# Filler matmuls in PE's waits, bank waits put first, and a new order of jobs in a post-norm decoder block

## The chip, the cores and the metric

The kernel runs on all 8 cores of one Trainium2 chip, each on its own 256 rows, without any exchange between the cores. The metric is the device time of the slowest core in microseconds. The median of the kernel before is 188.43 us over three runs (188.23 to 189.04). Engines are called PE (matmul), DVE (vector), ACT (scalar), POOL and SP (issue of DMAs) as in the profile.

## The reference, cut to what matters

Input x is 32 x 64 rows of 256; every core takes 256 rows, that is two tiles of 128 rows, called 0 and 1. Three sublayers follow each other, each as x = layernorm(x + sublayer(x)):

```python
# 1. Hopfield attention, 8 heads of 128, memory of 256 rows
xi = layernorm(x) @ Wq.T;  K, V = layernorm(memory) @ Wk.T, @ Wv.T
for _ in range(3):
    scores = (xi @ K.T) * exp(log_beta)
    w = entmax15(scores)            # square(clip(s/2 - tau, 0)), sums to 1
    xi = w @ V
out = xi @ Wo.T
# 2. latent cross-attention, 16 heads, context 64 x 64 per batch row
q = x @ Wq.T @ w_kc_q @ W_qr;  k = rope(ctx) @ W_kr
out = softmax(q @ k.T) @ rope(ctx) @ w_kc_kv.T @ Wo.T
# 3. dense
out = x @ (weight * scale).T + bias
```

## The kernel before, in words

All matmuls are fp32. The block is written by hand as five queues. Each engine has threads of stages: `p` prepares weights, `0` and `1` are the attention of the two tiles, `t` and `u` are what follows for tile 0 and tile 1, `f` is a check of convergence at the end. The constant `TURNS` holds one string for each engine; each letter says whose next stage the engine issues, so the strings are the order of work, and within a thread the order never changes. An engine waits in its queue at each stage until the semaphores of that stage are there.

**Thread p.** `JOBS` numbers the weight jobs of PE, each of which fills one PSUM bank and is then copied out by ACT or DVE (`prep_out`): mem_t, x_t, then k0, q0 to k3, q3, v0 to v3, kv_t (all from the two normalised inputs), and then, in two halves, b0, b1, n0, n1, m0, a0, a1 and b2, b3, n2, n3, m1, a2, a3. These last ones fold the weights of the second sublayer: n multiplies W_qr and W_kr, m multiplies kcq with the copied n, a multiplies xwq with the copied m, b multiplies xwo and kckv. The jobs n, m and a stream 64 columns a matmul, the b jobs 256. Late p jobs alternate between banks 6 and 7. Copies of the n, m, a and b jobs are ACT's. SP loads the second halves of xwo, kcq and xwq when b1, m0 and a1 are done.

**Threads 0 and 1.** For each step s of three: `scores` (four pairs of heads, two matmuls each, banks 0 to 3), then on DVE `top` and `low`, a bound from the eight largest scores; on ACT `spread`, which takes the scores out of PSUM; three evaluations of Newton steps for tau (`resid` on ACT and DVE, `moments` and `solve` on DVE); `weights` (pairs 0 to 2 on DVE, pair 3 on ACT); on PE `turn`, four transposes for each pair (banks 4, 5), `square` on ACT, on PE `xi` (four matmuls a pair, banks 4, 5), and `move_xi` on ACT. The next step's scores of a pair wait for its move_xi.

**Threads t and u.** `project` in four parts, one for each pair of heads, residual and norm (DVE with one POOL operation), `turn_x`, `queries` 0 and 1, `scores_lat`, softmax in two halves (`shift`, `sum`, `normalise` on DVE, `exp` on ACT, one normalise on POOL), `turn_probs` 0 and 1, `contexts`, `project_lat`, residual and norm, `turn_dense`, `dense`, residual and norm, store. Copies between them are split between ACT (half 0) and DVE (half 1).

In the order before, PE works in the middle third as follows: m0, a0, a1, b2; tile 0's turns and xi of step 1; its scores of step 2 with b3 in between; tile 1's turns with n2 and n3 in between, its xi and scores; m1, a2, a3; tile 0's turns of step 2. On DVE the tops of tile 1 in step 2 come after three of tile 0's four moments of evaluation 1.

`bank_free` (in `pe_program`) makes PE wait until the reader of the bank's last content is done. `attend`, `later` and `prepare` there issue a job. In most of them the waits for operands stand ahead of the wait for the bank.

Of the kernel before, what the change touches and what calls it, by code (L numbers as in the profile page):

```python
# [7 lines left out]
P = 128  # L8
# [42 lines left out]
LATENT_BANKS = ((6, 7), (0, 1))  # L51
# [44 lines left out]
class Plan:  # L96
# [87 lines left out]
    def slots(self):  # L184

        found, scores, turns = {}, 0, 0
        for c, what in self.order("PE"):
# [13 lines left out]
    "PE": "ppppp0ppppp000ppp111p1ppppp000000000001101111111111pppp0000000000p0011p1p111111111ppp000000t00tt111t"  # L201
           "111u1t1uttuutuuuttuttuuufuttuu",
    "DVE": "pppppp0pp0000p001000100010100100001010101010101010000p0010101001000111111111111111111111010100000000"
           "0010101010100001010101010101010000010100100100011111111111111101110110110010000000000000010111010000"
           "01011010101010101010100100011111111111111111111111tttuutttttutfutuuuuututufututu",
    "ACT": "ppppppppp0000ppp0001111pp00011100000110100011111001100p1p1000111p1000p11100000010110pp01p110000111p1"
           "00101p111p1000p111000p0010110001111111t1t1uttuttuuuutu",
    "POOL": "p0pp10p101tfututututu",
# [48 lines left out]
def decoder_kernel(nc, ins, out):  # L257
    with ExitStack() as ctx:
# [66 lines left out]
        norm_var, norm_std, norm_rstd = (sb(n, [P, 2 * TILES]) for n in ("norm_var", "norm_std", "norm_rstd"))  # L325
        row_stats, row_mv = sb("row_stats", [P, TILES, 6]), sb("row_mv", [P, TILES, 2])
# [48 lines left out]
        flag_step, arrived = sem("flag_step"), sem("arrived")  # L375
# [11 lines left out]
        def programs(plan, w):  # L387
# [446 lines left out]
            def pool_program(pool):  # L834
# [75 lines left out]
            def pe_program(pe):  # L910
# [30 lines left out]

                def attend(j, what):
# [3 lines left out]
                    if stage == "scores":  # L946
                        if s == 0 and plan.fast:
                            emptied_of(pe, "k", k)
                            emptied_of(pe, "q", k)
                        bank_free(bank, str(j), what)  # L950
# [6 lines left out]
                    elif stage == "turn":  # L957
                        bank_free(bank, str(j), what)
                        for h in heads:
# [6 lines left out]
                    elif stage == "xi":  # L966
                        if plan.fast and s == 0:
                            for i in range(2):
                                emptied_of(pe, "v", 2 * (k // 2) + i)
                        bank_free(bank, str(j), what)  # L970
# [8 lines left out]
                def later(c, what):  # L979
# [3 lines left out]
                    if stage == "project":  # L983
                        if q == 0:
                            bank_free(one, c, what)
                            if plan.fast:
                                pe.wait_ge(ld_wo, 16)
                        pe.wait_ge(*xi_there(j, STEPS - 1, q))
# [5 lines left out]
                    elif stage == "turn_x":  # L994
                        pe.wait_ge(w.row_step[j], ROW["norm", 0, 0])
                        bank_free(one, c, what)
                        for t in range(CT):
                            ins_ = transpose(chunks(j)[:, t, :], row[:, j, P * t:P * (t + 1)], ident)
                    elif stage == "queries":
                        pe.wait_ge(*lat_there(j, "x_out"))  # L1000
                        if plan.fast:
# [7 lines left out]
                    elif stage == "scores_lat":  # L1009
                        for half in range(2):  # L1010
                            pe.wait_ge(*lat_there(j, "queries_out", half))
                        if plan.fast:
                            emptied_of(pe, "kv_t", 0)
                        bank_free(one, c, what)
                        bank_free(two, c, what)
# [5 lines left out]
                    elif stage == "turn_probs":  # L1021
                        if q:
# [3 lines left out]
                        bank_free(LATENT_BANKS[j][q], c, what)  # L1026
# [3 lines left out]
                    elif stage == "contexts":  # L1030
                        for half in range(2):
                            pe.wait_ge(*lat_there(j, "probs_out", half))
                        bank_free(one, c, what)
                        bank_free(two, c, what)
# [229 lines left out]
```

## Time and profile before

| | |
|---|---|
| median of three runs | 188.43 us |
| profiled execution, slowest core (3) | span 186.9 us |
| spans of all cores | 183.4 to 186.9 us |
| mean granted clock of core 3 | 0.865 |
| PE busy | 147.7 us, 79% |
| DVE busy | 132.6 us, 71% |
| ACT busy | 97.3 us, 52% |
| chain that ended last | PE 57%, DVE 21%, ACT 11%, issue 5% |

The profile is one execution; its time is its span, from the first to the last instruction of the slowest core, and what lies around it is the 1.5 us by which the median is longer. A record of PE is one pass: an fp32 matmul leaves two records, an fp32 transpose one. The granted clock is 1.00 for 2.4 GHz and 0.50 for 1.2 GHz. Lines of the timelines merge neighbours of one kind, and the number in brackets at their end is the idle time ahead of them, with the engine that ended it. Timelines, windows and chain are of core 3 where no other core is named.

### The profile page before, as it was taken

How to read it: one execution, taken by the hardware profiler on the slowest of the kernel's cores; microseconds unless marked ns; L12 is line 12 of the kernel's file. 1: busy time of each engine (PE TensorE's matmuls, PEld its weight loads, DVE VectorE, ACT ScalarE, POOL GpSimd, SP SyncE). 2: the span in 40 equal slices, each digit the busy share in tenths (PEclk: the TensorE clock that was granted, in tenths of full speed). 3: DMA queues.
4: the chain of work that ended last, by engine and by line, in shares of the span. 5: the costliest groups of instructions: out<-in, count | busy, mean ns of one | idle time of the engine just before them, and what ended most of it. 6: DMA issues, size and time to landing. Idle time of an engine off the chain costs nothing.

```text
span 186.9 us, 3161 instructions; the slowest of 8 cores (183.4 to 186.9 us)
## 1 busy us (share of the span) xinstructions
PE 147.7 (79%) x995; PEld 126.1 (67%) x995; DVE 132.6 (71%) x437; ACT 97.3 (52%) x226; POOL 15.7 (8%) x50
## 2 busy tenths in 40 slices
PE   0299999527789896998989998999999397968420
PEld 0178867326678896977868997979898295846210
DVE  1504369999989699999788899998302867861750
ACT  3440227795885949685858948896511223210000
POOL 2000017000000300000000000000100120210510
PEclk9999999955599999558999995589999969987955
DMA  4899999460000001416000000000000000000001
GB/s 96 149 394 311 318 311 219 140 188 0 0 0 4 0 5 25 144 44 181 0 5 0 2 4 0 0 0 4 0 2 4 0 0 4 0 0 0 5 21 48
DMA packets 3269, 12.26 MB, mean 66 GB/s; under 512 B 368, under 2 KB 1136, under 8 KB 2416
## 3 DMA queue, kind: packets, MB, share of 16 engines
q1 hardware_dynamic: 3248, 12.00, 22.4%
q8 instruction: 11, 0.18, 0.4%
q14 instruction: 10, 0.08, 0.2%
HBM read 11.74 MB, written 0.26 MB: 64 GB/s over the span
## 4 chain that ended last, share of the span: by engine, by line
PE 57%; DVE 21%; ACT 11%; issue 5%; DMA 2%; POOL 1%; SPq 0%; ACTq 0%; DVEq 0%
PE banks L973 8%; PE banks L1129 8%; DVE moments L675 7%; PE banks L961 6%; PE banks L953 5%; PE banks L1049 5%; PE banks L1007 5%; DVE top L643 4%; PE banks L1092 4%; PE banks L990 4%; ACT resid L562 3%; ACT resid L569 3%; PE banks L1085 2%; DMA x<-x_dram 2%; ACT weights_t L578 2%
## 5 line engine op out<-in xcount | busy, mean ns | idle before, releaser
L675 DVE BATCH_NORM_STATS2 moments<-resid 128x6 f32<-128x512 f32 x72 | 47.6, 695 | 4.8 <-ACT resid L569 2.1
L569 ACT ACTIVATE resid<-resid,neg_u 128x256 f32<-128x256 f32 x84 | 35.5, 497 | 9.5 <-DVE neg_u L709 5.9
L973 PE MATMUL banks<-weights_t,v 128*128 128x128 f32 x192 | 24.1, 279 | 1.9 <-ACT weights_t L578 1.2
L973 PEld LDWEIGHTS banks<-weights_t,v 128*128 128x128 f32 x192 | 22.7, 191 | 3.5 <-ACT weights_t L578 2.2
L562 ACT ACTIVATE resid<-banks,neg_low 128x256 f32<-128x256 f32 x48 | 18.4, 483 | 6.0 <-DVE neg_low L661 6.0
L643 DVE MAX8 top<-banks 128x8 f32<-128x256 f32 x48 | 18.0, 419 | 2.6 <-PE banks L953 2.3
L961 PE MATMUL banks<-consts,resid 128*128 128x128 f32 x96 | 16.5, 322 | 3.5 <-DVE resid L667 2.9
L961 PEld LDWEIGHTS banks<-consts,resid 128*128 128x128 f32 x96 | 13.4, 169 | 6.9 <-DVE resid L667 4.3
L667 DVE TENSOR_SCALAR resid<-resid,neg_u 128x256 f32<-128x256 f32 x60 | 17.5, 346 | 0.2
L578 ACT ACTIVATE weights_t<-banks 128x512 f32<-128x512 f32 x24 | 13.7, 600 | 7.5 <-PE banks L961 7.4
L1129 PE MATMUL banks<-wk,xwq 128*128 128x64 f32 x64 | 14.1, 422 | 2.7 <-ACT wk L440 2.7
L1129 PEld LDWEIGHTS banks<-wk,xwq 128*128 128x128 f32 x64 | 13.8, 332 | 2.9 <-issue 2.9
L953 PE MATMUL banks<-k_t,xi_t 128*128 128x256 f32 x64 | 14.9, 381 | 0.0
L953 PEld LDWEIGHTS banks<-k_t,xi_t 128*128 128x128 f32 x64 | 11.7, 190 | 1.7 <-issue 0.4
L1111 PE MATMUL banks<-wkr,wqr 64*96 64x64 f32 x64 | 7.9, 307 | 5.2 <-ACT latent_o L440 5.2
L1111 PEld LDWEIGHTS banks<-wkr,wqr 64*96 64x96 f32 x64 | 7.5, 218 | 6.0 <-issue 6.0
L582 ACT ACTIVATE xi_t<-banks 128x256 f32<-128x256 f32 x24 | 9.1, 382 | 4.1 <-PE banks L973 4.1
L1049 PE MATMUL banks<-latent_o,resid 128*128 128x256 f32 x32 | 9.1, 447 | 1.7 <-ACT resid L604 1.7
L1007 PE MATMUL banks<-row_t,latent_q 128*128 128x128 f32 x64 | 9.2, 313 | 1.1 <-ACT row_t L590 1.1
L1007 PEld LDWEIGHTS banks<-row_t,latent_q 128*128 128x128 f32 x64 | 9.0, 227 | 1.4 <-issue 1.3
L840 POOL TENSOR_TENSOR span<-top,neg_low 128x8 f32<-128x8 f32 x6 | 1.2, 208 | 100.0 <-DVE neg_low L661 100.0
L1049 PEld LDWEIGHTS banks<-latent_o,resid 128*128 128x128 f32 x32 | 7.1, 226 | 3.5 <-issue 2.3
(120 smaller groups left out, 205.4 us busy)
## 6 DMA issues: line engine op xcount, KB each, us to landing
xwo<-xwo_dram SPq DMA_DIRECT2D x2, 1024.0 KB, 10.2
xwq<-xwq_dram SPq DMA_DIRECT2D x2, 1024.0 KB, 15.1
kcq<-kcq_dram SPq DMA_DIRECT2D x2, 768.0 KB, 13.5
wo<-wo_dram SPq DMA_DIRECT2D x1, 1024.0 KB, 11.7
wq<-wq_dram SPq DMA_DIRECT2D x1, 768.0 KB, 9.7
wqr<-wqr_dram SPq DMA_DIRECT2D x1, 768.0 KB, 15.6
wv<-wv_dram SPq DMA_DIRECT2D x1, 512.0 KB, 10.5
kckv<-kckv_dram SPq DMA_DIRECT2D x1, 512.0 KB, 15.2
```

Source lines behind the costliest of these rows:

```text
L562: ins_ = nc.scalar.activation(by_head(resid0, j)[:, h, :], bank[:, h % 2, :], ACT.Relu, bias=neg_low[:, j, h:h + 1])._wait_ge(w.bound_step ...
L569: ins_ = nc.scalar.activation(by_head(resid, j)[:, h, :], by_head(resid0, j)[:, h, :], ACT.Relu, bias=neg_u[:, j, h:h + 1])._wait_ge(w.sol ...
L578: nc.scalar.activation(weights_t[:, j, 2 * k:2 * k + 2, :], halves(slots[str(j), ("turn", s, 0, k)]), ACT.Square)._wait_ge(w.weights_turne ...
L643: ins_ = nc.vector.max(top[:, j, h, :], bank[:, h % 2, :])._wait_ge(w.scores_ready[j], pair_count(s, k))
L667: ins_ = nc.vector.tensor_scalar(by_head(resid, j)[:, h, :], by_head(resid0, j)[:, h, :], neg_u[:, j, h:h + 1], 0.0, ALU.add, ALU.max)._wa ...
L675: ins_ = nc.vector.bn_stats(moments[:, j, 2 * k:2 * k + 2, :].rearrange("p h m -> p (h m)"), r.rearrange("p h n -> p n h"))._wait_ge(there ...
L953: ins_ = matmul(halves(bank)[:, h % 2, :], query, k_t[:, h, :], start=True, stop=True)
L961: ins_ = transpose(quarters(bank)[:, 2 * (h % 2) + t, :], by_head(resid, j)[:, h, P * t:P * (t + 1)], ident)
L973: ins_ = matmul(quarters(bank)[:, h % 2, :], v[:, t, P * h:P * (h + 1)], weights_t[:, j, h, P * t:P * (t + 1)], start=(t == 0), stop=(t == ...
L1007: ins_ = matmul(chunks(j)[:, g, :], latent_q[:, t, P * g:P * (g + 1)], row_t[:, j, t, :], start=(t == 0), stop=(t == CT - 1))
L1049: ins_ = matmul(banks[:, one, 0:HID], lat_c_t[j][:, g, :], latent_o[:, g, :], start=(g == 0), stop=(g == CHUNKS - 1))
L1129: ins_ = matmul(bank[:, at:at + XD], xwq[:, h % XHALF, P * c:P * (c + 1)], m_sb[:, h, :], start=True, stop=True)
```

## The change: what it does

1. `keep_warm` issues filler matmuls ahead of eight of PE's jobs, 56 in all, 128x128 by 128x128 in fp32, from a constant tile `idle` into the bank that the job is about to overwrite. `WARM` holds their counts: 12 before mem_t, 3 before a0 (job 20), 19 before a2 (job 27), 1 before tile 0's first turn of step 0, 7 before tile 0's first turn of step 2, 3 and 7 before turn_probs 0 of t and u, 4 before turn_dense of t. They stand behind the wait for the bank and ahead of the wait for the operands. Before mem_t PE waits for POOL's memset of the tile.
2. In every job the wait for the bank comes first. queries 1 no longer repeats the wait for the a jobs.
3. The strings of `TURNS` are new for PE, DVE, ACT and POOL. What moves on PE: n1 from ahead of tile 0's turns of step 0 to behind tile 1's first xi of step 0; tile 0's scores of step 1 all come before tile 1's turns; b3, n2 and n3 come right behind b2, ahead of tile 0's turns of step 1; t.project 3 comes ahead of tile 1's turns of step 2; u.project 1, 2 and 3 come ahead of t.queries; u.scores_lat comes ahead of t.turn_probs, u.turn_probs 0 ahead of t.contexts; t.project_lat comes after u.contexts; the matmul of the check comes after t.dense.
   On ACT: v0's copy comes ahead of tile 0's first spreads, v2, kv_t, b0 and b1 later than before; in step 1 the copies of a0 (ahead of tile 0's last residual), a1, b2 and b3 come ahead of tile 1's residuals of evaluation 1; m1's copy comes behind tile 1's last spread.
   On DVE: tile 1's tops of step 1 come two moments later, those of step 2 four earlier, between tile 0's solve operations; tile 0's weights of steps 0 and 1 each come behind one or two more moments of tile 1; the check's last part comes at the very end.
   On POOL: both rotates come ahead of the first limit, ffn_scale and the check's part later.

```diff
 TURNS = {
-    "PE": "ppppp0ppppp000ppp111p1ppppp000000000001101111111111pppp0000000000p0011p1p111111111ppp000000t00tt111t"
-           "111u1t1uttuutuuuttuttuuufuttuu",
+    "PE": "ppppp0ppppp000ppp111p1pppp00000000000011111p1111111ppppppp000000000000111111111111ppp0000000t0ttt111"
+           "11111utuuuttutuuuttutuututtfuu",
...
+WARM = {
+    ("p", "prep", 27, 0): 19, ("p", "prep", 0, 0): 12, ("p", "prep", 20, 0): 3, ("u", "turn_probs", 0, 0): 7,
+    ("0", "turn", 2, 0): 7, ("t", "turn_dense", 0, 0): 4, ("t", "turn_probs", 0, 0): 3, ("0", "turn", 0, 0): 1,
+}
...
+        idle = sb("idle", [P, P])
...
+                        nc.gpsimd.memset(idle[:, :], 0.0078125).then_inc(idle_ready, 1)
...
+                def keep_warm(bank, c, what):
+
+                    if plan.fast:
+                        for _ in range(WARM.get((c, what[0], what[1], what[3]), 0)):
+                            matmul(banks[:, bank, 0:P], idle[:, :], idle[:, :], start=True, stop=True)
...
                     elif stage == "turn_probs":
+                        bank_free(LATENT_BANKS[j][q], c, what)
+                        keep_warm(LATENT_BANKS[j][q], c, what)
                         if q:
                             pe.wait_ge(w.row_step[j], ROW["normalise", 0, q])
                         else:
                             pe.wait_ge(w.row_pool[j], POOLED["normalise", 0, q])
-                        bank_free(LATENT_BANKS[j][q], c, what)
...
                     bank_free(number, "p", what)
+                    keep_warm(number, "p", what)
                     if kind == "mem_t":
...
+                if plan.fast:
+                    pe.wait_ge(idle_ready, 1)
                 for c, what in plan.order("PE"):
```

## Rows read from the trace of the kernel before

**Rows 1.** The page: span, PE in its first part, granted clock in 40 slices.

```profile
span 186.9 us, 3161 instructions; the slowest of 8 cores (183.4 to 186.9 us)
...
PE 147.7 (79%) x995; PEld 126.1 (67%) x995; DVE 132.6 (71%) x437; ACT 97.3 (52%) x226; POOL 15.7 (8%) x50
...
PEclk9999999955599999558999995589999969987955
```

**Rows 2.** Windows of PE: stretch, its length, busy us (records), granted clock, DMA share, GB/s.

```profile
74.90:85.10 10.20, 10.12 (x46) 0.50 0.40 110
...
112.50:122.60 10.10, 9.30 (x43) 0.50 0.00 0
```

**Rows 3.** Timeline of PE: start us, us, engine, line, tiles, records, idle before.

```profile
40.75 4.77 PE L1111 MATMUL banks<-wkr,wqr 64*96 64x64 f32 x32 [5.25 <-ACT latent_o L440]
...
74.98 7.06 PE L1129 MATMUL banks<-wk,xwq 128*128 128x64 f32 x32 [1.82 <-ACT wk L440]
...
81.97 1.98 PE L1137 MATMUL banks<-xwo,kckv 128*64 128x256 f32 x8
...
85.78 1.17 PE L961 MATMUL banks<-consts,resid 128*128 128x128 f32 x8 [0.23 <-ACT weights_t L578]
...
92.73 1.08 PE L1137 MATMUL banks<-xwo,kckv 128*64 128x256 f32 x8
...
97.36 1.57 PE L1111 MATMUL banks<-wkr,wqr 64*96 64x64 f32 x16
...
108.72 3.68 PE L1120 MATMUL banks<-wq,kcq 96*128 96x64 f32 x32
...
113.30 7.06 PE L1129 MATMUL banks<-wk,xwq 128*128 128x64 f32 x32 [0.89 <-ACT wk L440]
...
120.15 3.33 PE L961 MATMUL banks<-consts,resid 128*128 128x128 f32 x16
```

**Rows 4.** Windows of PE, core 1: the a2 and a3 stretch.

```profile
113.30:120.30 7.00, 5.47 (x35) 0.64 0.00 0
```

**Rows 5.** Windows of PE: the xi and the m1 stretch.

```profile
101.62:105.43 3.81, 3.81 (x33) 1.00 0.00 0
108.72:112.30 3.58, 3.58 (x33) 1.00 0.02 5
```

**Rows 6.** Timeline of DVE: the weights of tiles 0, 0 and 1.

```profile
82.52 1.65 DVE L667 TENSOR_SCALAR resid<-resid,neg_u 128x256 f32<-128x256 f32 x6
...
119.28 1.65 DVE L667 TENSOR_SCALAR resid<-resid,neg_u 128x256 f32<-128x256 f32 x6
...
129.03 1.67 DVE L667 TENSOR_SCALAR resid<-resid,neg_u 128x256 f32<-128x256 f32 x6
```

**Rows 7.** Timeline of PE: the last third.

```profile
130.06 1.04 PE L961 MATMUL banks<-consts,resid 128*128 128x128 f32 x8
...
147.55 0.41 PE L998 MATMUL banks<-consts,row 128*128 128x128 f32 x2 [2.15 <-DVE row L767]
...
149.06 5.44 PE L1007 MATMUL banks<-row_t,latent_q 128*128 128x128 f32 x32 [1.09 <-ACT row_t L590]
...
177.03 1.84 PE L1062 MATMUL banks<-ffn_wt,row_t 128*128 128x256 f32 x4 [0.78 <-ACT row_t L607]
```

**Rows 8.** Tile wk on PE: records, ns min/median/max, first and last start.

```profile
L1085 PE MATMUL banks<-mem_t,wk x16: 379/379/765, 10.0 to 21.3; 128*128 128x256 f32 x16
```

**Rows 9.** Timeline of ACT: the residuals of both tiles in step 1.

```profile
80.81 3.30 ACT L569 ACTIVATE resid<-resid,neg_u 128x256 f32<-128x256 f32 x8 [0.78 <-DVE neg_u L709]
```

**Rows 10.** Windows of DVE: two stretches of the softmax, and 88 to 99.

```profile
147.20:152.50 5.30, 5.07 (x10) 0.76 0.00 0
154.50:166.60 12.10, 9.86 (x22) 1.00 0.01 1
88.00:99.00 11.00, 8.66 (x29) 1.00 0.01 3
```

**Rows 11.** Windows of all engines: busy us and counts of PE, PEld, DVE, ACT, POOL.

```profile
130.06:144.25 14.19, 13.85 (x104) 12.74 (x102) 3.37 (x12) 4.58 (x10) 0.79 (x2) 1.00 0.01 2
```

More of the change, by code:

```diff
@@ L946, in attend @@
                     if stage == "scores":
+                        bank_free(bank, str(j), what)
+                        keep_warm(bank, str(j), what)
                         if s == 0 and plan.fast:
@@ L958, in attend @@
                         bank_free(bank, str(j), what)
+                        keep_warm(bank, str(j), what)
                         for h in heads:
@@ L966, in attend @@
                     elif stage == "xi":
+                        bank_free(bank, str(j), what)
                         if plan.fast and s == 0:
@@ L969, in attend @@
                                 emptied_of(pe, "v", 2 * (k // 2) + i)
-                        bank_free(bank, str(j), what)
+                        keep_warm(bank, str(j), what)
                         for h in heads:
@@ L987, in later @@
                                 pe.wait_ge(ld_wo, 16)
+                            keep_warm(one, c, what)
                         pe.wait_ge(*xi_there(j, STEPS - 1, q))
@@ L994, in later @@
                     elif stage == "turn_x":
+                        bank_free(one, c, what)
+                        keep_warm(one, c, what)
                         pe.wait_ge(w.row_step[j], ROW["norm", 0, 0])
-                        bank_free(one, c, what)
                         for t in range(CT):
@@ L1009, in later @@
                     elif stage == "scores_lat":
+                        bank_free(one, c, what)
+                        bank_free(two, c, what)
+                        if plan.fast:
+                            emptied_of(pe, "kv_t", 0)
+                        keep_warm(one, c, what)
                         for half in range(2):
                             pe.wait_ge(*lat_there(j, "queries_out", half))
[L1012 to L1015, printed above, removed]
                         for g in range(CHUNKS):
@@ L1030, in later @@
                     elif stage == "contexts":
+                        bank_free(one, c, what)
+                        bank_free(two, c, what)
+                        keep_warm(one, c, what)
                         for half in range(2):
                             pe.wait_ge(*lat_there(j, "probs_out", half))
-                        bank_free(one, c, what)
-                        bank_free(two, c, what)
                         for b in range(2):
@@ L1041, in later @@
                     elif stage == "project_lat":
+                        bank_free(one, c, what)
                         if plan.fast:
@@ L1044, in later @@
                                 emptied_of(pe, "b", i)
-                        bank_free(one, c, what)
+                        keep_warm(one, c, what)
                         for g in range(CHUNKS):
```

31 lines of the change are left out of this document (17 added, 14 removed).

## The prediction

> **What bounds the kernel now.** I read the page first, then the windows cut at the edges of the granted clock, then the timelines of PE, DVE and ACT, then the chain of waits. PE is busy 147.7 of 186.9 us, but the clock row shows four dips [rows 1]. Cut at those dips, PE runs at half clock (1.2 of 2.4 GHz) for 10.2 us from 74.9 and for 10.1 us from 112.5, and is busy 10.12 and 9.30 us of them [rows 2]. So a good part of PE's busy time is the price of the clock, and the change goes after that. The reader is to see next what runs in these stretches. From 74.98 it is a0, a1 (7.06 us for 32 records), from 113.30 a2, a3 (7.06 us again) [rows 3]. The core with the highest clock from 113.3 to 120.3 has 0.64; the other seven have 0.50 to 0.56 [rows 4].
>
> Is idleness what lets the clock fall? From 108.72 to 112.30 PE is busy 3.58 of 3.58 us, with m1, and the clock falls at 112.4 all the same, although the PE had been full with xi at 101.62 and held full speed [rows 5]. m1 has as many records as xi in the same time, but each streams 64 columns [rows 3], not 128. m, a and n all are such narrow jobs. I read this as: narrow jobs lower the clock even back to back, and waits are the smaller cause.
>
> What ends last before 130 us is DVE as much as PE: tile 0's weights of step 1 come at 82.52, those of step 2 at 119.28, tile 1's at 129.03 [rows 6]. PE starts tile 0's step-2 transposes at 120.15 and tile 1's at 130.06 [rows 3, 7], each about 1 us behind DVE. A warm a2, a3 alone would therefore give only that 1 us. From 130.06 on it is PE, then a ladder of short steps between PE, DVE and ACT until u.dense ends at 178.9 [rows 7] and DVE normalises the last rows.
>
> **The change, part by part.** Prices: a dummy is a 128x128 fp32 matmul, two records as in xi, where 32 records take 3.81 us [rows 5]: 0.24 us warm. At half clock 16 transposes, one record each, take 3.33 us [rows 3]: 0.42 us a dummy. The 56 cost 13 us warm and 23 us cold if nothing hides them.
>
> *Start (12 dummies).* PE has nothing until 8.2 us, so they are free, and so are the memset and PE's wait for it. Yet the slowest record of the k jobs takes 765 ns against 379 in the middle [rows 8], and it is in k0, the first: PE starts slow. Upper end: k0's four records and x_t and q0, together 2.1. Lower end 0, if the pause between the dummies and 8.2 lets the clock go, or the loads that q0 waits for come no earlier. I take 1.0 us gained, passed on to DVE, which is fed by PE up to 28 us.
>
> *New order, step 0.* n1 leaves the front of tile 0's transposes (it and n0 took 4.77 us from 40.75 [rows 3]) and comes into tile 1's xi, and costs 1.5 us there (n2 took 1.57 [rows 3]). DVE is the bound there, so the first move gives nothing; the second puts m0 back by 1.5, but a0 began 1.8 us after m0 ended, behind four spreads of ACT. I put a0 at 74.5 instead of 74.98. The bank waits put first cost nothing: the banks' readers are done before the data are.
>
> *b3, n2, n3 ahead of tile 0's step-1 transposes.* Before, PE ended these at 86.95. Now a0, a1, b2, b3, n2, n3 all stand ahead. The 3 dummies (0.7 us) in front of a0 only bridge ACT's copy of m0 and stand between narrow jobs, so I hold a0, a1 cold: 7.0, then b2, b3 (1.98 cold, 1.08 warm [rows 3]) 3.5, n2, n3 (1.57 warm, 2.39 cold each) 3.6, the 16 transposes 2.4: end at 91.0 to 91.3, 4.3 us later. Warm all through it would be 3.7 + 2.2 + 3.1 + 1.9: 85.4, 1.5 earlier. ACT makes it worse: its queue now has the copies of a1, b2, b3 ahead of tile 1's residual, which began right after 80.81 [rows 9]; DVE's queue has tile 1's moments ahead of tile 0's weights. With b3 ending at 85.0 the weights come near 88 instead of 82.5, hidden by PE's n3. DVE's idle time from 88 to 99 is only 2.3 us (8.66 of 11.00 busy [rows 10]); it cannot swallow this. b3, n2, n3 are gone from 92.73 to 101, which returns 4.2 us to PE: step-2 scores of tile 0 end 3.0 late, m1 at 111.7, 0.7 early. Tile 0's step-2 weights, behind tile 1's tops, I put at 121.7, 2.4 late; tile 1's at 131.4.
>
> *19 dummies ahead of a2, 7 behind a3.* 111.7 plus the 19. Ends: 4.5 warm and 8.0 cold; I take 6.0, since the clock has just fallen when they start and a dense run raised it elsewhere. a2, a3: 3.7 to 7.06, I take 4.2, as they start warm. The 7: 1.7 to 2.9, I take 2.0. Transposes 2.4. That is 126.3, then xi and four projects, 3.8 + 3.5 and a 0.2 us wait: 133.8 against 130.06. Call this lateness d = 3.7.
>
> *The end.* From tile 1's transposes, PE did 13.85 us of work up to 144.25 [rows 11], with t.project 3 and both t.queries (32 records, 3.6 us) ahead of u.project's last parts. Both are now out of the way, so u.project ends at 139.8 + d, and t.queries hides u's norm: the 2.15 and 1.09 us waits [rows 7] around 147.55 go, and u.queries no longer runs at half clock (5.44 us [rows 7], 3.7 warm). Tile t's softmax can start at 145.6 + d instead of 147.2. What is late next is DVE: 5.07 and 9.86 us busy in the two stretches of the softmax [rows 10], less 1.5 that belongs to the norm, plus 1.5 of hand-overs: 15 us, so the last contexts end at 160.9 + d. Two project_lat of 3.65 us, then residual to dense 5.6 (6.7 before, with u.dense cold and the flag in between): 173.8 + d against 178.9. The 3, 7 and 4 dummies here lie beside DVE; bare they would cost 3.3 warm. The flag's three small operations at the very end run beside the store. Gain 5.1.
>
> Sum: 3.7 - 5.1 = -1.4, rounded -1.5 us. The profiled span of 186.9 becomes 185.4; the median stands 1.5 above the span (188.43), so 186.9 us.
>
> The Trainium skill (TensorE: Matmul & The Clock Gate, in its section on HAM oscillation) has it that idle gaps between bursts put the clock back and back-to-back matmuls keep it. By that rule the dummies do their whole work, which is the first rival. This trace disagrees at 112.4 us, with PE busy 3.58 of 3.58 us.
>
> **The rivals.**
> (1) *The clock holds.* For it: the dips do lie at waits (1.8 and 0.9 us ahead of a0 and a2). Against it: [rows 5]. Then the step-1 transposes end at 85.4, the 19 dummies sit in time in which PE waits for DVE, d is about -2 (1.0 from the start, 1 from DVE's gaps), and the time is 188.4 - 7.1 = 181.3 us. Chance 0.2.
> (2) *The dummies become work (slower).* One mechanism: at a2 the PE's lead is gone and the 26 dummies stand in PE's queue in front of tile 0's last transposes, with the clock down. Step 1 fully cold (19.1 us from 74.5) ends at 93.6; m1 at 113.5, dummies 6.0, a2, a3 6.0, seven dummies 2.9, transposes 3.3, then 7.5: 139.2, d = 9.1, +4.0: 192.4 us. It decides from d = 5.1 on, that is where tile 1's step-2 transposes start after 135.2. For it: seven of eight cores cold in a2. Against it: dense work has raised the clock each time. Chance 0.3.
> (3) *A draw.* The new order at the end gives 4 to 5 us and the cold middle takes the same: 188.4 us. Chance 0.15.
> My forecast has 0.35; its own range is 185.0 to 188.0.
>
> **How the numbers follow.** A change of 0.5% (0.9 us) is about what can be told from none. Faster: rival 1 with 0.2 and nearly all of the forecast: 0.53. Same: 0.17. Slower: 0.3. The range, 182.0 to 192.0, leaves out part of rival 1 and the far end of rival 2.
>
> **What would show it.** Right: granted clock near 0.5 in a0 and a1 on most cores; ACT idle before tile 1's first step-1 residual by some 4 us; the 19 dummies on the chain of waits, 5 to 7 us long; no PE idle time ahead of u.turn_x, and u.queries near 3.7 us; softmax to end some 5 us shorter. Wrong: clock 1.0 through a0 to n3 (then rival 1), or tile 1's step-2 transposes after 135 us (rival 2). If u.project ends no earlier against those transposes than before, the last step fails.

## The result, and the profile after

The changed kernel takes 190.66 us, the median of four runs; the kernel before, run beside it on the same chip, takes 188.74. The ratio over the undisturbed runs is 1.0154, with a 95% interval of 1.0081 to 1.0228: slower, by about 2.9 us. The forecast was 186.9 us. In some executions the cores of one die run at a lower clock throughout; these, and any execution more than 1.5% above the fastest of its kernel, are left out of the ratios, even where only a single core was late, and the rest are called undisturbed.

The profiled execution took 189.5 us, but the span of its slowest core is only 185.7 us: 1.2 shorter than before, where 1.5 were forecast. So 3.8 us lie outside the span, where before it was 1.5. The page of the kernel after, span, PE and granted clock in 40 slices (before: [rows 1]):

```profile
span 185.7 us, 3379 instructions; the slowest of 8 cores (180.4 to 185.7 us)
PE 154.2 (83%) x1107; PEld 133.6 (72%) x1107; DVE 131.9 (71%) x437; ACT 97.0 (52%) x226; POOL 15.8 (9%) x51
PEclk9999999755799998559999987999999999999855
```

The view of all cores of the kernel after: span and mean granted clock.

```profile
core 0: 180.5 us, clock 0.941
core 1: 182.1 us, clock 0.943
core 2: 184.3 us, clock 0.915
core 3: 182.6 us, clock 0.923
core 4: 185.7 us, clock 0.898
core 5: 183.0 us, clock 0.928
core 6: 180.4 us, clock 0.937
core 7: 181.2 us, clock 0.941
```

The mean of the eight spans fell from 185.1 to 182.5 us and the clock rose on every core (0.850 to 0.876 before). The page shows core 4, the slowest, and that is the one core that is not like the rest. Two windows of PE over the same stretch, first on core 0, then on core 4 (stretch, length, busy us and records, granted clock, DMA share, GB/s):

```profile
72.70:83.00 10.30, 9.87 (x93) 1.00 0.62 178
```

```profile
72.70:83.00 10.30, 10.30 (x50) 0.50 0.30 76
```

a0 and a1 run at the full 2.4 GHz on core 0 and on six others, and at 1.2 GHz on core 4 alone. Timeline of PE on core 0 (start, us, line, tiles, records, idle time before; L968 is the scores, L1147 the m jobs, L954 the fillers, L1156 the a jobs, L1164 b, L1138 n, L977 the transposes):

```profile
74.10 3.76 PE L1156 MATMUL banks<-wk,xwq 128*128 128x64 f32 x32 [0.17 <-ACT wk L447]
77.78 2.20 PE L1164 MATMUL banks<-xwo,kckv 128*64 128x256 f32 x16
79.92 2.64 PE L1138 MATMUL banks<-wkr,wqr 64*96 64x64 f32 x32
...
106.55 4.46 PE L954 MATMUL banks<-idle 128*128 128x128 f32 x38
110.85 3.68 PE L1156 MATMUL banks<-wk,xwq 128*128 128x64 f32 x32
114.37 1.78 PE L954 MATMUL banks<-idle 128*128 128x128 f32 x14
117.00 1.18 PE L977 MATMUL banks<-consts,resid 128*128 128x128 f32 x8 [0.85 <-DVE resid L674]
...
126.94 1.04 PE L977 MATMUL banks<-consts,resid 128*128 128x128 f32 x8
```

and the same view of core 4:

```profile
65.70 3.62 PE L968 MATMUL banks<-k_t,xi_t 128*128 128x256 f32 x16
69.15 3.68 PE L1147 MATMUL banks<-wq,kcq 96*128 96x64 f32 x32
72.67 1.51 PE L954 MATMUL banks<-idle 128*128 128x128 f32 x6
73.98 6.93 PE L1156 MATMUL banks<-wk,xwq 128*128 128x64 f32 x32
80.83 2.99 PE L1164 MATMUL banks<-xwo,kckv 128*64 128x256 f32 x16
83.77 2.63 PE L1138 MATMUL banks<-wkr,wqr 64*96 64x64 f32 x32
...
110.50 5.99 PE L954 MATMUL banks<-idle 128*128 128x128 f32 x38
116.33 3.68 PE L1156 MATMUL banks<-wk,xwq 128*128 128x64 f32 x32
119.85 1.78 PE L954 MATMUL banks<-idle 128*128 128x128 f32 x14
...
131.35 1.04 PE L977 MATMUL banks<-consts,resid 128*128 128x128 f32 x8
```

Core 4 falls before the gap that the three fillers are to fill: PE goes without a pause from the scores through m0, m0 ends at 72.83, and the granted clock is 1.00 until 72.7 and 0.50 from 72.8 on, so the first filler already runs at half clock.

On core 0 PE still waits 0.85 us for DVE behind the last seven fillers: there all 26 of them stand in time in which PE had nothing to do. On core 4 they are work, as the chain of waits shows (start, us, what):

```profile
110.71 5.78 PE banks L954 x38
```

Now the end. Timeline of DVE and of SP's store (SPq) behind u.dense, kernel before:

```profile
179.04 0.42 DVE L751 TENSOR_TENSOR y<-banks,row_bias 128x256 f32<-128x256 f32 x1 [2.19 <-PE banks L1062]
...
181.24 1.11 SPq L550 DMA_DIRECT2D out_dram<-out_row  x2
...
181.53 0.41 DVE L767 TENSOR_SCALAR out_row<-y,row_mv,row_rstd 128x256 f32<-128x256 f32 x1
```

and after:

```profile
177.23 0.42 DVE L758 TENSOR_TENSOR y<-banks,row_bias 128x256 f32<-128x256 f32 x1 [2.02 <-PE banks L1088]
...
179.43 1.11 SPq L557 DMA_DIRECT2D out_dram<-out_row  x2
...
179.72 0.41 DVE L774 TENSOR_SCALAR out_row<-y,row_mv,row_rstd 128x256 f32<-128x256 f32 x1
180.04 0.27 DVE L824 TENSOR_REDUCE worst_all<-banks 1x1 f32<-1x128 f32 x1
180.35 0.14 DVE L826 TENSOR_SCALAR too_far<-worst_all 1x1 f32<-1x1 f32 x1
180.52 0.14 DVE L828 CAST flag<-too_far 1x1 int32<-1x1 f32 x1
```

The flag is ready at 180.66. What follows it is not in these views. At the end of its program each engine waits for the flag, loads it, and branches: over a second, general version of the kernel if the flag is 0. The trace's own records of these branches, start and length in us, with the end of the span:

```
                      PE branch      DVE branch     ACT branch     span ends
before, core 3        177.7 + 3.6    182.2 + 0.1    176.8 + 0.0    186.9
after, core 4         181.5 + 3.8    181.5 + 0.1    181.5 + 0.0    185.7
```

Before, PE's branch of 3.6 us began while u's last residual had still to be added, and was over before the last rows were. After, no engine can branch until the very last operation of DVE is done. From u's last residual (y) to the end of the span it is 6.5 to 7.9 us on the cores before, mean 7.2, and 8.3 to 8.8 after, mean 8.5. That is 1.3 us inside the span on the mean, and something more outside.

The 1.3 us are a balance of two things. Before, SP ends the span: it waits for the last store, and from the store's issue to the end of that wait it is 2.3 to 3.5 us on the cores. After, the store is over in 1.7 to 1.8 us on all eight, and PE's branch ends the span; the 16 KB that are fetched behind it start at 182.5 us on core 4, after the store's end at 181.9. The other traces agree: with the flag last 1.7 to 1.8 us on all cores, with the flag early 2.3 to 4.2 on 90 of 104. On the other 14 it is 1.7 to 1.9, and there PE's branch is a long one, 4.4 to 5.1 us. This looks as if the store and what PE's branch fetches get in each other's way; no run tests it.

### The profile page after: what moved, and what is told of

It reads as the page before. It is cut to its first block, busy times and chain, and to the rows that moved or that the text cites. A ratio compares the mean times of both kernels' runs of the same rounds, so it can differ in the third digit from the quotient of the medians.

```text
span 185.7 us, 3379 instructions; the slowest of 8 cores (180.4 to 185.7 us)
## 1 busy us (share of the span) xinstructions
PE 154.2 (83%) x1107; PEld 133.6 (72%) x1107; DVE 131.9 (71%) x437; ACT 97.0 (52%) x226; POOL 15.8 (9%) x51
## 4 chain that ended last, share of the span: by engine, by line
PE 62%; DVE 16%; ACT 9%; issue 7%; DMA 2%; POOL 1%; DVEq 0%; ACTq 0%; POOLq 0%
PE banks L990 13%; PE banks L968 10%; DVE moments L682 5%; PE banks L1156 5%; PE banks L977 4%; PE banks L1147 4%; PE banks L954 4%; PE banks L1073 4%; PE banks L1119 4%; PE banks L1008 4%; ACT weights_t L585 4%; ACT resid L576 3%; PE banks L1112 2%; PE banks L1027 2%; PE banks L1164 2%
## 5 line engine op out<-in xcount | busy, mean ns | idle before, releaser
L954 PE MATMUL banks<-idle 128*128 128x128 f32 x112 | 18.2, 328 | 2.7 <-POOL idle L871 1.4
L954 PEld LDWEIGHTS banks<-idle 128*128 128x128 f32 x112 | 17.0, 237 | 3.1 <-issue 2.9
L977 PE MATMUL banks<-consts,resid 128*128 128x128 f32 x96 | 14.4, 297 | 2.4 <-ACT weights_t L585 1.9
L977 PEld LDWEIGHTS banks<-consts,resid 128*128 128x128 f32 x96 | 11.6, 152 | 5.1 <-DVE resid L674 3.7
L968 PE MATMUL banks<-k_t,xi_t 128*128 128x256 f32 x64 | 14.5, 379 | 0.0
L968 PEld LDWEIGHTS banks<-k_t,xi_t 128*128 128x128 f32 x64 | 11.9, 190 | 1.4
L1164 PE MATMUL banks<-xwo,kckv 128*64 128x256 f32 x32 | 6.0, 528 | 6.3 <-ACT kv_diag_t L447 6.3
L1156 PE MATMUL banks<-wk,xwq 128*128 128x64 f32 x64 | 10.6, 346 | 0.0
L1156 PEld LDWEIGHTS banks<-wk,xwq 128*128 128x128 f32 x64 | 10.6, 262 | 0.0
L1164 PEld LDWEIGHTS banks<-xwo,kckv 128*64 128x64 f32 x32 | 2.9, 189 | 8.5 <-issue 8.1
L1138 PEld LDWEIGHTS banks<-wkr,wqr 64*96 64x96 f32 x64 | 6.6, 190 | 3.0 <-issue 2.9
L1138 PE MATMUL banks<-wkr,wqr 64*96 64x64 f32 x64 | 7.0, 277 | 1.7 <-ACT latent_o L447 1.7
```

The costliest lines, as they stand in the source:

```text
L954: matmul(banks[:, bank, 0:P], idle[:, :], idle[:, :], start=True, stop=True)
L968: ins_ = matmul(halves(bank)[:, h % 2, :], query, k_t[:, h, :], start=True, stop=True)
L977: ins_ = transpose(quarters(bank)[:, 2 * (h % 2) + t, :], by_head(resid, j)[:, h, P * t:P * (t + 1)], ident)
L1138: ins_ = matmul(bank[0:QS, to:to + XD], wqr[at, h // 2, QS * t:QS * (t + 1)], wkr[at, h // 2, :], start=True, stop=True)
L1156: ins_ = matmul(bank[:, at:at + XD], xwq[:, h % XHALF, P * c:P * (c + 1)], m_sb[:, h, :], start=True, stop=True)
```

## The experiments

Each kernel was compared with runs of the kernel before on the same chip. On the chip of the first four the clock stood at 0.81 in dense stretches on most cores, the kernel before took 202.1 us there, and only differences between the four, and their times outside the span, are used.

**Is the 3.8 us outside the span a property of the kernel?** The changed kernel again, no edit.

> The changed kernel again, beside the others on one chip. Its profiled run took 189.5 us with a slowest span of 185.7 us, 3.8 us outside the span; the profile of before has 186.9 us of span for 188.43 us. Expected: ratio to before 1.01 to 1.02, and again 3.3 to 4.1 us between the slowest span and the time. If the 1.5 us of before was a chance of that run, before shows 3 to 4 us outside its span here too, and then the changed kernel should not be slower at all by its spans.

208.2 us against 202.1; outside the span 3.4 to 4.0 us in all seven runs, as in the four of the result (3.4 to 4.1), against 1.5 to 1.6 in the eleven of before. It is the kernel's own.

**The flag early.** All of the change but the check's three operations, which go back to where they were; the ends of the strings:

```diff
 TURNS["PE"]:
-           "11111utuuuttutuuuttutuututtfuu"
+           "11111utuuuttutuuuttutuutfuttuu"
 TURNS["DVE"]:
-           "...ttuuttttuttuuutuuututtufututuf"
+           "...ttuuttttuttuuutuuutufttfuututu"
```

> The check's last parts (worst, the transpose and the flag) come ahead of the last residuals, as before the change; all else as changed. Theory A, the tail: in the changed kernel all five engines load the flag and branch only after the last norm, and PE's branch alone lasts 3.78 us (181.52 to 185.3), while the store is done at 181.9. With the flag early the branches of PE, ACT and POOL lie beside the last norm, and the span ends with the store: 1.5 to 2.5 us shorter than the changed kernel, ratio to before about 1.00. Theory B, the fillers: 112 more matmul records and their loads cost the time outside the spans; then this gains under 0.7 us.

204.8 us, 3.4 less than the changed kernel on the same chip, where 1.5 to 2.5 were expected, with 1.5 to 1.6 us outside the span. It is still 2.7 us more than before there, where about the same time was expected: with the clock at 0.81, the rest of the change is a loss. Repeated on a chip where the clock was not held down:

> The changed kernel with the three operations of the check moved back: f.worst ahead of t's first residual, f.flag behind t's first norm on DVE, f.turn_worst ahead of u.project_lat on PE; all 56 fillers and all other orders as in the change. Theory A (the change's slowdown is the late flag: the engines load it and branch after the last store, and with the 56 fillers in PE's program its branch of 3.8 us and one more instruction fetch of 16 KB fall behind the span): the time outside the span is 1.5 us, the spans 180 to 183.5 us, the time 182 to 185, ratio to before 0.975 to 0.99. Theory B (the new orders and fillers themselves cost time, the late flag little): 187.5 to 190, ratio 1.00 to 1.015.

Ratio to before 0.984 (0.973 to 0.994), from only two undisturbed runs, 183.1 and 185.6 us; outside the span 1.48 to 1.58 in all six. The other four took 186.1 to 189.1 us because one core each was late, at 184.5 to 187.6, while the rest of its die was not. Over all six the median is 186.7, against 187.4 for before, so the typical gain is under 1 us. Cores 0 and 3 of the view of all cores:

```profile
core 0: 179.1 us, clock 0.943
...
core 3: 184.5 us, clock 0.901
```

From u's last residual to the end it is 7.2 us again, a mean over the cores. So the three operations at the end cost 1.3 us inside and 2.4 outside the span, 3.7 by the traces and 3.4 by the medians of the first chip. Without them the change is somewhat faster than before where the clock is not held down. Theory A holds for the cost of the flag, and theory B falls; of its range of 182 to 185 us the median missed, as one core is late in most runs.

**What makes the time outside?** No fillers at all (`WARM = {}`), orders of the change, flag last:

> The changed kernel with no fillers (the memset and the wait for it stay). Theory A says the fillers are beside the matter for the tail: time outside the span stays, and the clock is lower on most cores (mean 0.86 to 0.88), with spans 1 to 4 us longer than the changed kernel's, ratio 1.02 to 1.035. Theory B: shorter by 1 to 3 us than the changed kernel.

209.7 us, yet only 1.5 to 1.6 outside. So the late flag alone does not do it. Only the 12 fillers at the start taken out (`WARM` without its entry for mem_t), flag last:

> The changed kernel without the 12 fillers ahead of mem_t. The start: PE's first k, q and x_t jobs at half clock again, 1 to 2 us lost in the span (the changed kernel's k1 ended at 12.6 us, 15.4 before). Theory A2: with 48 instructions less the outside part may fall to 1.5 us, which would hide this loss; theory A in its first form: stays at 3.9 us and the kernel is 1 to 2 us slower than the changed one.

Undisturbed runs 186.7 and 188.7 us, the other two 191.1 and 209.1; outside 1.51 to 1.57 in all four. Is it the place of the twelve, or their number in PE's program? The same twelve moved:

```diff
 WARM = {
-    ("p", "prep", 0, 0): 12, ("t", "turn_probs", 0, 0): 3, ...
+    ("t", "turn_probs", 0, 0): 15, ...
```

> The changed kernel with the flag last and its 12 start fillers moved ahead of t's first turn_probs, so that PE's program is as long as in the changed kernel. Without the 12 the time outside the span was 1.51 to 1.57 us. Theory A (the length of PE's program sets whether the last branch fetches beyond the span): 3.4 to 4.2 us outside. Theory B (the fillers at the start act through their place): 1.5 us outside. The time is 190 to 195, as some 2 us of the moved fillers lie on the path.

3.5 to 3.9 us outside in all four runs. The place does not matter, the number of fillers in PE's program does. The last test of this kind takes before's orders, with all 56 fillers and the flag last:

```diff
 PE, before's order, its end:
-    ... f.turn_worst, u.project_lat, t.turn_dense, t.dense, u.turn_dense, u.dense
+    ... u.project_lat, t.turn_dense, t.dense, f.turn_worst, u.turn_dense, u.dense
 DVE, before's order: f.flag moves behind u.norm of the last residual
```

> Before's orders, bank waits first, all 56 fillers, and the flag last (f.flag behind u's last norm, f.turn_worst behind t.dense). Against the same orders without fillers (1.5 us outside the span) it has only PE's longer program. Theory A (outside span comes from the flag last together with the longer program of PE): 3.4 to 4.1 us outside the span, time 190 to 194. Theory B (it comes from something of the new orders): 1.5 us outside.

195.2 us, ratio 1.038 (1.030 to 1.045), outside 3.6 to 4.2; the new orders have no part in it. Before's orders with the flag last and no fillers:

> The kernel before with bank waits first and no fillers, only the check's transpose and flag put last as in the change. Theory A in its first form (the late branch alone) says 0.6 us more inside the span and 2.4 more outside, ratio 1.015. Theory A2 (a late branch costs outside the span only where PE's program has grown so that one more fetch of 16 KB of instructions is needed behind the branch; the variant without fillers had the flag last and 1.55 us outside): 0.6 to 1 us in all, 1.5 us outside.

191.0 us, ratio 1.023 (1.014 to 1.033), outside 1.5 to 1.6: more than I expected, and part of it is the next experiment's. In sum, over every run of the eighteen kernels of this study: flag early, 1.5 to 1.7 us outside, with none to 59 fillers; flag last and none or 44 fillers, 1.5 to 1.6; flag last and 56, 3.4 to 4.2.

**Bank waits first, alone.** Before's strings and `WARM = {}`, the rest of the change as it is, that is the turned waits and the memset with PE's wait for it:

> Before's orders on all engines, no fillers, flag early; left of the change: the waits for banks ahead of the waits for operands, and the memset of the idle tile with PE's wait for it. Theory A (reordered waits cost nothing, both must be over anyway): ratio 0.997 to 1.003, so the 2.3% of the kernel with the flag last and no fillers is all the late flag's. Theory B (the waits themselves cost, as those that used to be over while PE was busy now stand singly): 1.005 to 1.015.

Ratio 1.011 (1.005 to 1.018), where I had priced the edit at nothing. Four of eight cores had a mean clock of 0.847 to 0.850, before one of eight in its profile. The counter-test keeps the change with the flag early and puts the waits of all jobs without fillers back:

```diff
                     elif stage == "queries":
-                        bank_free(LATENT_BANKS[j][q], c, what)
-                        if plan.fast and not q:
+                        pe.wait_ge(*lat_there(j, "x_out"))
+                        if plan.fast:
                             for i in range(4):
                                 emptied_of(pe, "a", i)
-                        pe.wait_ge(*lat_there(j, "x_out"))
+                        bank_free(LATENT_BANKS[j][q], c, what)
```

> The changed kernel with the flag early, all 56 fillers, and the waits in the order of before (operands, then bank) in the jobs of attend and later that have no fillers. Theory A (the bank wait ahead of the operand wait costs by itself, as in the kernel that had nothing but it and took 1.0114 of before): 1 to 2 us less than the flag-early kernel, spans of the cores at full clock 178 to 179.5 where that had 179.1 to 180.7. Theory B (in that kernel the clock fell at other times by chance and the order of waits costs nothing): the same spans, 179.1 to 180.7, ratio 0.975 to 0.99.

Ratio 0.987 (0.978 to 0.996), fastest run 183.2, median 185.8, and the seven cores with a0 and a1 at full clock end at 180.5 us on the mean against 180.4: not to be told from the kernel with the waits turned. What the edit costs seems to hang on where the clock then falls, and beside the fillers it costs nothing that could be measured. That is as far as the runs go.

**What is the new end worth?** The order of the change as far as a3, before's order behind it, 56 fillers, flag early:

> The order of the change on each engine as far as a3 (PE), tile 0's last solve of step 2 (DVE), its last weights (ACT) and tile 1's last limit (POOL), behind these the order of before, with the flag early as before; all 56 fillers. It isolates the new order of the end (u.project ahead of t.queries, u.scores_lat ahead of t.turn_probs, t.project_lat behind u.contexts). If the new end gains the 5.1 us of the prediction, this kernel takes 187 to 189 us. If the new end only trades (project_lat of t later, u.project earlier) and the middle and start hold the gain, it is within 1 us of the changed kernel with the flag early, 182 to 185.

Ratio 1.001 (0.996 to 1.005), from four undisturbed runs of 186.6 to 188.2. The other nine took 190.3 to 195.5 us, each with one or two late cores, and the median of all thirteen is 191.3: this kernel is hit harder by a core that falls. Two cores on which DVE's first copy of v comes at the same time (25.6 us) end at 184.3 here and at 179.9 with the new end: 4.4 us. All cores with a0 and a1 at full clock, six here and seven there, end at 184.6 and 180.4 on the mean: 4.2. The forecast had 5.1. Timeline of PE on core 4, the place that the new end removes:

```profile
144.50 0.41 PE L1017 MATMUL banks<-consts,row 128*128 128x128 f32 x2 [2.04 <-DVE row L774]
146.00 5.21 PE L1027 MATMUL banks<-row_t,latent_q 128*128 128x128 f32 x32 [1.09 <-ACT row_t L597]
```

In the kernel after, core 4 again, the same two steps read

```profile
145.03 0.38 PE L1017 MATMUL banks<-consts,row 128*128 128x128 f32 x2
146.39 1.16 PE L1040 MATMUL banks<-kv_diag_t,resid 64*64 64x64 f32 x64 [0.97 <-DVE resid L778]
147.82 3.81 PE L1027 MATMUL banks<-row_t,latent_q 128*128 128x128 f32 x32 [0.28 <-issue]
```

**The new end alone**, behind before's order as far as a3, flag early, first without fillers, then with these:

```diff
 WARM = {
-    ... a2: 19, a0: 3, first turn of step 2: 7, first turn of step 0: 1
+    ... a2: 4, a0: 7
```

> Orders of before up to a3 and tile 0's last solve, the new orders behind that, the flag early, no fillers. The end alone. My prediction put the end's gain at 5.1 us with d = 0; from u.project's last part to u.dense's end 34.0 us against 34.6 before with both t.queries now inside. Theory A: 3 to 5 us faster than before, 1.5 us outside the span. If the end gives nothing, 0.

> As the one before, with fillers cut to the waits that PE had in the kernel before: 12 at the start, 7 ahead of a0 (1.8 us of waiting), 4 ahead of a2 (0.9 us), 3, 7 and 4 at the end. Theory C (fillers that fit the wait cost nothing and give back the clock): 3 to 5 us faster than without fillers at full clock. Rival: where the die's clock is granted 0.81 for dense work, more matmul work draws it down sooner and gives this back.

190.7 us, ratio 1.021 (1.013 to 1.029), without; 186.2 us, ratio 0.997 (0.992 to 1.001), with. The order alone is a loss: without fillers the clock falls in the softmax, and from u's first residual to t's second it is 27 to 29 us on the cores against 25.5 after. Timeline of PE on core 4 of the kernel without fillers, u's contexts at 1.98 us for the 1.09 that they take at full clock:

```profile
166.45 1.98 PE L1060 MATMUL banks<-resid,kv_diag 64*64 64x256 f32 x16 [1.09 <-DVE resid L795]
```

The new end needs its fillers. The other half of that test, fillers and bank waits on before's orders with the flag early, was run on the first chip only:

> The orders of before with the 56 fillers and the bank waits first. The flag stands early here. Theory A: no tail; the clock holds on some cores as in the changed kernel; but 19 fillers stand where PE waited 0.9 us, so up to 3.6 us are added ahead of tile 0's last transposes, less what the clock gives back (3.4 us in a2 and a3): ratio 0.99 to 1.01. Theory B: 1 to 3 us slower than before, as the changed kernel.

209.6 us, 4.8 more than the same fillers with the new orders and the flag early (204.8). Elsewhere the kernel with before's orders, all fillers and the flag last took 1.038 of before, the changed kernel 1.015. The fillers need the orders as much as the orders need them.

These kernels also tell what the wait ahead of a0 does, since before's orders have 1.8 us of it. With no filler in it a0 and a1 run at half clock on all eight cores, 7.0 to 7.1 us; with three (the 195.2 us kernel) they are at full clock throughout on one of eight; with seven (the 186.2 us kernel) on all eight.

**Why one core in eight falls.** First b2, 256 columns a matmul, was put between m0 and a0 in place of a0's three fillers:

```diff
-    jobs += [... ("n", 1), ("m", 0), ("a", 0), ("a", 1), ("b", 2), ...]
+    jobs += [... ("n", 1), ("m", 0), ("b", 2), ("a", 0), ("a", 1), ...]
-    ("p", "prep", 20, 0): 3,
```

> The changed kernel with the flag early; weight job b2 (256 columns a matmul) stands between m0 and a0, where PE waits for the copy of m0, and a0's three fillers are gone. Theory A (on the one core of eight that is slowest the clock falls at 72.7 us because PE has only 64-column jobs and a wait from 69 us on, and costs that core 3.5 to 4 us): with b2 there no core falls, the slowest span is within 2 us of the others, the time 181 to 183. Theory B (the fall is set by something earlier): one core in eight still falls, 183 to 187.

> The two edits together: flag early, waits of the jobs without fillers in the order of before, b2 ahead of a0. Theory A of both: 179.5 to 182 us, ratio 0.96 to 0.975. If only b2 helps: 181 to 183. If neither: 183 to 187.

(The second has the waits put back as well.) Both theories missed: 190.2 and 188.7 us, ratios 1.013 (1.005 to 1.020) and 1.006 (1.002 to 1.010), and now six of eight cores fall in the first, all eight in the second. Timeline of PE on core 3 of the first:

```profile
74.34 1.97 PE L1160 MATMUL banks<-wk,xwq 128*128 128x64 f32 x16
77.14 3.08 PE L1160 MATMUL banks<-wk,xwq 128*128 128x64 f32 x16 [0.83 <-ACT latent_o L451]
```

and its windows of PE, with those of core 1, which did not fall, behind:

```profile
77.80:91.40 13.60, 13.60 (x72) 0.50 0.22 77
```

```profile
77.80:91.40 13.60, 12.54 (x109) 1.00 0.24 84
```

a1 now waits 0.83 us for ACT's copy of b2 out of its bank, and on five of the six cores the clock falls within 1.1 us behind that wait; cores 0 and 1 have the same wait and keep theirs. On core 7 it falls at 75.0, where m0 ends at 75.1 and PE has had no pause. So more fillers into the gap ahead of a0, six instead of three, with the waits put back; and, as the rival, three more ahead of m0 instead:

> The flag-early kernel with waits of jobs without fillers in the order of before, and six fillers ahead of a0 where the change has three. Theory A (one core in eight falls to half clock at 73 us for want of work while PE waits for m0's copy): more fillers there hold all cores at full clock, slowest span 181 to 183, time 182.5 to 184.5 in every undisturbed run, the typical core 0.5 to 1 us later. Theory B (the fall is already decided by the 64-column job m0 ahead of it): one core still falls, 184 to 187.

> As the kernel with waits back and three fillers ahead of a0, and three more ahead of m0. Theory B (the 64-column m0 decides the fall): no core falls at 73 us, slowest span 181.5 to 183, time 183 to 184.5, the typical core 0.9 us later as the three fillers lie on PE's path at 0.3 us each. Theory A: one core still falls, 184.5 to 188.

Six before a0: 183.8 us, all six runs between 183.4 and 184.3, ratio 0.983 (0.981 to 0.986); no core of the 48 has a span above 182.8, and in the profiled execution a0 and a1 are at full clock on all eight. Its gap ahead of a0, timeline of PE on core 0:

```profile
73.08 1.56 PE L960 MATMUL banks<-idle 128*128 128x128 f32 x12
74.47 3.68 PE L1154 MATMUL banks<-wk,xwq 128*128 128x64 f32 x32
```

From the start of m0 to that of a0 it is 4.9 us, with three fillers 4.6 (70.57 to 75.15 on core 4 of the flag-early kernel). Three before m0: at least one core at 185 to 188 us in eight of twelve runs, median 187.5. So by the times the fillers behind m0 help and those ahead of it do not, and three more there cost 0.3 us. This kernel beats both: 3.5 us less than before on its chip.

That the late core falls for want of work in the gap, theory A, does not follow from this, and the traces speak against it. Off the first chip, six traced kernels have the change's order up to a0, three fillers ahead of it and cores that fall there, seven in all. Each time the clock falls in the last 0.4 us of m0 or right at its end, with PE busy without a pause through the 4 us before, as on core 4 above. Fillers that stand behind m0 cannot prevent such a fall. What they could do is end it sooner: the fall behind m1 on core 4, with 19 fillers behind it, lasts from 110.3 to 113.7, the one behind m0 from 72.7 to 83.0. With six fillers no core fell there in the one execution that was traced, so how they help stays open.

## Why the prediction was wrong, point by point

The step that failed is the last of the sum: "The flag's three small operations at the very end run beside the store." I had looked at the operations (0.55 us) and at the store, and not at what waits for the flag: all five engines, each with a load and a branch behind it. It measured 1.3 us inside the span and, with PE's program lengthened by 56 fillers, 2.4 outside. These 3.7 us are the size of the whole distance from 186.9 to 190.7. "What is queued behind the waiting instruction" should have been asked of the end of the program too.

PE's branch takes 3.4 to 5.2 us on every core of every kernel here, and in the traces of before and after a fetch of 16 KB of instructions starts 0.9 to 1.4 us behind its begin. The Trainium skill (Advanced Engine Details and Errata, Control Flow Timing) gives a compare-and-branch 108 ns; DVE's 0.07 us is of that order, PE's is not, and the measurement decides. The Trainium skill (Runtime: NRT & Kernel Launch, Instruction fetch mechanics) has the likely reason: the sequencer reads ahead in a straight line, in pages of 16 KB, and a taken branch to a page that is not there stops until it is fetched. The packets of 16 KB in the trace agree. That the 2.4 us outside are one more such stall, for which 56 fillers carry PE's program over the edge of a page and 44 do not, fits all eighteen kernels but was not seen: those with the flag last and 1.5 us outside have a last packet behind their span as well. What runs in those 2.4 us stays open.

The other steps, in the order of the forecast:

*Narrow jobs lower the clock even back to back, waits are the smaller cause* [rows 5]. The first half stands, the second is wrong. With the waits filled, a0 and a1 held the clock on seven of eight cores, where all eight had been at half clock; the waits were the larger cause. But on core 4 it fell at 72.7, at the end of m0, and at 110.3 in m1, with PE busy throughout, as at 112.4 before; why on this core and not on the other seven stays open. The Trainium skill's rule that was weighed there (TensorE: Matmul & The Clock Gate, HAM oscillation) came out better than my reading of the trace on the seven, and not on core 4.

*Start, 1.0 gained.* The slowest record of the first weight jobs (before: [rows 8]) is now

```profile
L1112 PE MATMUL banks<-mem_t,wk x16: 379/379/454, 8.8 to 18.6; 128*128 128x256 f32 x16
```

and DVE's first copy of v comes at 26.2 us, a mean over the cores, against 26.9 without the twelve fillers and 27.2 before. 0.7 from the fillers, 1.0 in all: right, as far as a mean of eight cores tells.

*Step 1, a0 to n3 cold, transposes 4.3 us later.* Right on core 4 as to the mechanism (a0, a1 6.93 us against 7.0; ACT's residual of tile 1 from 84.43 instead of 80.81, 3.6 against "some 4"), too large by 1.7: they end at 89.4, as b3, n2 and n3 ran warm. Wrong on the other seven: on core 0 they end at 85.6, where rival 1 had 85.4.

*The 26 fillers.* 19 take 5.99 us and a2, a3 3.68 on core 4 (6.0 and 4.2 forecast), the seven 1.78 (2.0). Lateness d is 1.3 us there and not 3.7. On the other seven cores tile 1's transposes start at 128.3 on the mean, against 130.1 on the eight cores before: d is -1.8, where rival 1 had "about -2".

*The end, 5.1 gained.* 4.2 to 4.4 by the experiment. The forecast's own terms add up to 5.4: 145.6 and 15 are 160.6, and it went on with 160.9. On core 4, from tile 1's transposes to the end of u.dense it is 45.7 us against 48.8 before, 3.1 gained; 0.9 of what is missing is u.dense at half clock, as it was before [rows 7]; the forecast had taken it at 1.1:

```profile
175.08 1.98 PE L1088 MATMUL banks<-ffn_wt,row_t 128*128 128x256 f32 x4 [0.57 <-ACT row_t L614]
```

*Bank waits at nothing.* 1.1% alone (with the memset), nothing measurable beside the fillers.

So rival 1, "the clock holds", to which I gave 0.2, described seven of eight cores: its 181.3 us means a span of 179.8, and with the flag early the seven cores with a0 and a1 at full clock measured 179.1 to 182.2, mean 180.4. The time is that of the slowest core, though, and one of eight took the course of my forecast. That the span, 185.7, agrees with the 185.4 forecast is luck: on core 4 the middle came out 2.4 us better than forecast and the end 2.0 worse, the flag added 0.5 against the core of the page before, and that core happened to fall. Rival 2's point (transposes after 135.2) was not reached on any core of the changed kernel's trace; the kernel is slower, but not by its mechanism, nor was it a draw between middle and end.

## What to carry to other kernels

When an edit moves the last value on which the engines branch, count the branch itself, 3.4 us or more on PE here, as queued behind it, and compare the measured time with the span as well as the spans with each other: this loss was two thirds outside. Fillers in the gap ahead of narrow jobs can hold the clock at little cost, but the time is that of the unluckiest core, and here its clock fell ahead of the gap; look at the clock of all eight, since the page's core was the exception. And every filler lengthens the program: 56 fillers and a flag at the back, neither of which adds time outside the span in its own test, cost 2.4 us there together.

## What the runs showed of the hardware that was not expected

- A taken branch at the end of PE's program of some 1,100 recorded matmuls takes 3.4 to 5.2 us; DVE's, ACT's and POOL's take 0.1 or less.
- From the issue of the last store to the end of SP's wait for it is 1.7 to 1.8 us on all 56 cores traced with the flag last, and 2.3 to 4.2 on 90 of the 104 with the flag early, where PE's branch runs at about the same time.
- The granted clock can fall while PE is busy without a pause: on core 4 of the kernel after at 72.7 us, within 0.1 us of the end of 32 records of 96 rows and 64 columns.
- The time outside the span steps from 1.5 to 3.4 to 4.2 us with 12 more fillers in the program, wherever these stand, if the flag comes last, and not otherwise.
- On one chip, most cores held a granted clock of 0.81 through the dense stretches of kernels that ran at 1.00 elsewhere; the kernel before took 202.1 us there against 186.6 to 188.7 elsewhere. The Trainium skill (TensorE: Matmul & The Clock Gate, the note on the peak-current limiter) has a clock of 13/16 once three cores of a die run dense matmuls; the 0.81 agrees with its size. But on the other chips all eight cores ran the same dense stretches at 1.00 in undisturbed runs, and on this one it was not always a die: in the trace of before's orders with fillers, cores 2, 3, 6 and 7 had 0.81 and cores 0, 1, 4 and 5 had 1.00.
